# Four-stage fp32 kernel: attention scores in 64-row tiles, softmax denominators by DMA, pipeline through batch ends

## The edit

- q is no longer masked; q and k are stacked with 48 rows (three products of 16), two heads at once in the two halves of 64 partitions each. A score matmul has 48 or 49 rows and a `tile_position` of row 0 or row 64; the mask term stays on 128 rows.
- `ps_s` becomes two pairs of banks. DVE takes the maxima of a whole group in one reduction of 1024 elements. `ps_v` and the projection bank become one each.
- The maxima are no longer negated (the ones row of k is -1) and are turned in two halves; ACT issues the DMAs that place them.
- Denominators: `collect` and `spread` on PE are gone. GpSimd's queue stores rows of denominators to DRAM, loads them as 128x32, and after DVE's reciprocal stores and loads them spread out; four more DMAs merge the two halves of values. Nine DMAs a batch in all.
- The last two `mix_values` of a batch, its last `weigh` and its second `raw` move into the next batch; `normalize` and `project_out` come one batch later.
- Two of POOL's products for the weights go to ACT; the mask term has one operation instead of three. GpSimd's operations are reordered.
- Setup: counts of listed keys come from 64 bf16 one-hot tiles that PE sums with identity matmuls, in place of 64 dependent DVE operations; the block that loaded constants is part of the stage.

```diff
-    q_st = [sb(f"q_st{i}", [P, HEADS, S], F32R) for i in range(2)]
-    k_st = [sb(f"k_st{i}", [P, HEADS // 2, S], F32R) for i in range(2)]
+    st = [sb(f"st{i}", [P, 2, 4, C, S], F32R) for i in range(2)]
-    ps_s = [ps(f"s{b}", [P, 2, S]) for b in range(2)]
-    ps_t = [ps(f"t{b}", [P, 2, S]) for b in range(2)]
-    ps_v = [ps(f"v{half}", [P, C, S]) for half in range(2)]
-    bank0 = ps("bank0", [P, C, S])
-    bank1 = ps("bank1", [P, C, S])
+    ps_s = [ps(f"s{i}", [P, 2, C, S]) for i in range(2)]
+    ps_t = [ps(f"t{r}", [P, C, S]) for r in range(2)]
+    ps_v = ps("v", [P, C, S])
+    bank = ps("bank", [P, C, S])
...
 # GpSimd
+        def denominators(n, par, half):
+            if half == 0:
+                at_least(pool, d_den, n * 16)
+            pool.wait_ge(raw_done, 2 * n + half + 1)
+            pool.dma_start(den_rows[:, half], raw_v[par][half][16 * (1 - half)::32].rearrange("j c s -> j (c s)")).then_inc(d_row, 16)
+        def compact(n):
+            pool.wait_ge(d_row, 32 * (n + 1))
+            pool.dma_start(den[:], den_rows.rearrange("j h (m k) -> (j h m) k", k=32)).then_inc(d_den, 16)
+        def merge(n, par):
+            for j in range(4):
+                pool.dma_start(raw_v[par][0][32 * j + 16:32 * j + 32], raw_v[par][1][32 * j + 16:32 * j + 32]).then_inc(d_merge, 16)
+        def reciprocal_rows(n):
+            pool.wait_ge(rden_done, n + 1)
+            pool.dma_start(r_rows.rearrange("j h (m k) -> (j h m) k", k=32), rden[:]).then_inc(d_r, 16)
+        def spread(n):
+            pool.wait_ge(d_r, 16 * (n + 1))
+            pool.dma_start(r_rep[:].rearrange("p c s -> p (c s)"),
+                           r_rows.rearrange("j h s -> (j h) s").unsqueeze(1).to_broadcast([8, DH, C * S])).then_inc(d_rep, 16)
         def body(n, par, proj, maxi, finish):
             if proj:
                 masks(n + 2, par)
+            if finish:
+                denominators(n - 1, 1 - par, 0)
             if maxi:
                 weights(n + 1, 1 - par)
+            if finish:
+                denominators(n - 1, 1 - par, 1)
             if proj:
-                low_parts(n + 2)
+                low_part(n + 2, par, 0)
             if finish:
-                residual(n - 1)
+                compact(n - 1)
+            if proj:
+                low_part(n + 2, par, 1)
+            if finish:
+                merge(n - 1, 1 - par)
+            if not (isinstance(n, int) and n < 3):
+                residual(n - 3)
+            if finish:
+                reciprocal_rows(n - 1)
+                spread(n - 1)
...
 # VectorE
         def row_max(n, g):
-            for b in range(2):
-                dve.wait_ge(s_done, 2 * (n * GROUPS + g) + b + 1)
-                head = 4 * quad + 2 * b
-                dve.tensor_reduce(neg_max[:, qc, head:head + 2], ps_s[b][:], AX.X, ALU.max, negate=True).then_inc(red_done, 1)
+            dve.wait_ge(s_done, n * GROUPS + g + 1)
+            dve.tensor_reduce(top[:, qc, half].rearrange("p (r j c) -> p r j c", r=2, j=2)[:, :, cc], ps_s[g % 2][:], AX.X, ALU.max)\
+               .then_inc(red_done, 1)
...
 # TensorE, score_rows
-            for b in range(2):
-                if not (isinstance(n, int) and n == 0 and g == 0):
-                    pe.wait_ge(red_done, 2 * (n * GROUPS + g) + b - 1)
-                pe.matmul(ps_s[b][:], ident_bf[:], add_m[par][:, qc].unsqueeze(1).to_broadcast([P, 2, S]), start=True, stop=False)
-                for r in range(2):
-                    slot = 4 * quad + 2 * b + r
-                    ins = pe.matmul(ps_s[b][:, r], q_st[par][0:96, slot, qc * P:qc * P + P],
-                                    k_st[par][0:96, slot // 2], start=False, stop=(r == 1))
+            if not (isinstance(n, int) and n == 0 and g < 2):
+                pe.wait_ge(red_done, n * GROUPS + g - 1)
+            for r in range(2):
+                pe.matmul(ps_s[g % 2][:, r], ident_bf[:], add_m[par][:, qc].unsqueeze(1).to_broadcast([P, C, S]), start=True, stop=False)
+            for c in range(C):
+                for r in range(2):
+                    rows = slice(64 * r, 64 * r + 48)
+                    ins = pe.matmul(ps_s[g % 2][:, r, c], st[par][rows, 0, j, c, qc * P:qc * P + P], st[par][rows, 1, j, c],
+                                    start=False, stop=(c == C - 1), tile_position=(64 * r, 0))
 # TensorE, score_cols
-            for b in range(2):
-                pair = 2 * quad + b
-                pe.matmul(ps_t[b][:], k_st[par][0:97, pair, kc * P:kc * P + P],
-                          q_st[par][0:97, 2 * pair:2 * pair + 2], start=True, stop=True).then_inc(t_done, 1)
+            for c in range(C):
+                for r in range(2):
+                    rows = slice(64 * r, 64 * r + 49)
+                    ins = pe.matmul(ps_t[r][:, c], st[par][rows, 1, j, c, kc * P:kc * P + P], st[par][rows, 0, j, c],
+                                    start=True, stop=True, tile_position=(64 * r, 0))
...
 # TensorE, body
             for g in range(GROUPS):
                 if maxi:
                     score_rows(n + 1, 1 - par, g)
+                if g == 0:
+                    turn_max(n, 1)
+                if g == 5 and maxi:
+                    turn_max(n + 1, 0)
+                score_cols(n, par, g)
                 if g == 0 and proj:
                     project_q(n + 2, par)
                 if g == 1 and proj:
                     project_k(n + 2, par)
-                score_cols(n, par, g)
-                if finish:
-                    if g == 2:
-                        collect(n - 1)
-                    elif g == 3:
-                        spread(n - 1)
-                    elif g == 7:
-                        project_out(n - 1)
-                if maxi and g in (4, 5):
-                    project_v(n + 1, 1 - par, g - 4)
+                if maxi and g in (3, 4):
+                    project_v(n + 1, 1 - par, g - 3)
+                if g in (6, 7) and not (isinstance(n, int) and n < 2):
+                    project_out(n - 2, par, g - 6)
                 if g > 1:
                     mix_values(n, par, g - 2)
-            if maxi:
-                transpose_max(n + 1)
-            mix_values(n, par, GROUPS - 2)
-            mix_values(n, par, GROUPS - 1)
+                elif finish:
+                    mix_values(n - 1, 1 - par, GROUPS + g - 2)
...
 # ScalarE
+        def weight_parts(n, par):
+            act.activation(dense_w[:], off_t[:], ACT.Identity, bias=mix_n[par][:, 1:2], scale=mix_n[par][:, 2:3])
+            act.activation(sparse_w[:], cnt_t[:], ACT.Copy, scale=mix_n[par][:, 0:1]).then_inc(parts_done, 1)
 # setup on VectorE
-        for j in range(K_SPARSE):
-            for k in range(C):
-                if j:
-                    dve.wait_ge(g_step, base + (j - 1) * C + k + 1)
-                dve.scalar_tensor_tensor(out=cnt[:, k], in0=iota[:], scalar=idx_f[:, k, j:j + 1], in1=cnt[:, k],
-                                         op0=ALU.is_equal, op1=ALU.add).then_inc(g_step, 1)
+        for k in range(C):
+            for j in range(K_SPARSE):
+                dve.tensor_scalar(hot[:, j], iota_bf[:], idx_f[:, k, j:j + 1], None, ALU.is_equal).then_inc(hot_done, 1)
```

More of the change, by code:

```diff
@@ L155, in attention_layer, with members @@
     STACK_DMAS = 2 * TERMS * 2
+    CONSTS = ("ident", "iota")
+    def members(g):
+        half, cc, chunk = g // 4, g // 2 % 2, g % 2
+        return half, cc, 2 * half + cc, chunk
     block = ctx.enter_context(nc.Block())
@@ L169, in _ @@
             sp.dma_start(xs[n][:], t["xT"][n].rearrange("(k p) s -> p k s", p=P)).then_inc(d_xs[n], 16)
-        sp.dma_start(msk_u[:, 0], t["mask"].rearrange("(k p) s -> p k s", p=P)).then_inc(d_mask, 16)
-        sp.dma_start(msk_u[:, 1], t["maskT"].rearrange("(k p) s -> p k s", p=P)).then_inc(d_mask, 16)
+        sp.dma_start(msk_u[:], t["maskT"].rearrange("(k p) s -> p k s", p=P)).then_inc(d_mask, 16)
+        sp.wait_ge(zero, 6)
         def stack(n, par, half):
             sp.wait_ge(stack_free[half], n + 1)
[L179 to L182, removed]
+            for done, count, term, first, step in ((hi_done, n + 1, 0, 1, 1), (lo_done, 2 * n + 1, 1, 1, 2), (lo_done, 2 * n + 2, 2, 0, 2)):
+                sp.wait_ge(done, count)
+                for r in range(2):
                     for j in (2 * half, 2 * half + 1):
[L185 to L194, removed]
+                        rows = split[par][64 * r + 16 * j:64 * r + 16 * j + 16, first:first + step + 1:step].bitcast(F32)
+                        sp.dma_start(st[par][64 * r + 16 * term:64 * r + 16 * term + 16, :, j].bitcast(F32), rows)\
+                          .then_inc(d_stack[half][par], 16)
         stack(0, 0, 0)
@@ L277, in residual, with low_part @@
+        def low_part(n, par, i):
+            if i == 0:
+                pool.wait_ge(hi_done, n + 1)
+                if not (isinstance(n, int) and n < 2):
+                    for half in d_stack:
```

(121 more changed lines are left out.)

484 lines of the change are left out of this document (189 added, 295 removed).

## The computation

```python
Q, K, V = (proj(Wq, bq), proj(Wk, bk), proj(Wv, bv))        # 16 heads x 16
lam = 10.0 * exp(-5.0 * u_prev)                              # one per batch
scores = einsum('bhqd,bhkd->bhqk', Q, K) * 0.25
bias = lam * where(prior_mask, 0.0, -1.0)
dense_out = softmax(scores + bias) @ V
# sparse: 32 listed keys per query, a key may be listed several times
s_scores = where(prior_index_mask, einsum(Q, K[idx]) * 0.25, -inf)
sparse_out = softmax(s_scores) @ V[idx]
out = where(lam >= 1, sparse_out, dense_out)                 # one choice per batch
x = x + out @ Wo.T + bo
...                                                          # stages 2, 3 and 4
```

## Where the time went without the edit

| | before |
|---|---|
| median of 3 runs | 2168.57 us (2167.59 to 2168.61) |
| profiled execution, its own time / span | 2169.59 us / 2167.9 us |
| PE busy | 1993.4 us, 92% |
| DVE busy | 1620.8 us, 75% |
| ACT busy | 1220.5 us, 56% |
| POOL busy | 776.8 us, 36% |
| 0 to 925 us: PE, DVE, ACT, POOL busy | 866.82, 781.23, 530.63, 441.86 us |
| 925 to 1480 us (second stage): PE, DVE busy | 485.02, 413.82 us |
| granted TensorE clock, share of full | 0.973 |

### Profiler output for the unedited kernel

The page is one execution under the profiler, slowest core; times in us unless marked ns, Lnnn a source line. Parts: engine busy times, 40 slices in busy tenths (PEclk is TensorE's granted clock), DMA queues, the critical chain, the costliest instruction groups (busy, mean ns, idle before and its releaser), DMA issues. The chain is left out here.

```text
span 2167.9 us, 42832 instructions
## 1 busy us (share of the span) xinstructions
PE 1993.4 (92%) x14158; PEld 1630.0 (75%) x14158; DVE 1620.8 (75%) x2498; ACT 1220.5 (56%) x2588; POOL 776.8 (36%) x589
## 2 busy tenths in 40 slices
PE   3899999999999999939999999999995999999998
PEld 2566666666666666628888788888875999999997
DVE  6788888888888888857777777777763666666664
ACT  1466666666666666534665665656654555555553
POOL 4644444444444444133333433433320111111111
PEclk8999999999999999969999999999997999999998
DMA  3444444444444444210000000000002222222221
GB/s 94 108 109 107 107 107 107 107 107 107 107 107 107 107 107 107 55 29 1 1 0 0 0 0 0 0 0 0 0 0 88 69 71 87 65 87 66 86 70 59
DMA packets 121175, 137.52 MB, mean 63 GB/s; under 512 B 24240, under 2 KB 89776, under 8 KB 121136
## 3 DMA queue, kind: packets, MB, share of 16 engines
q1 hardware_dynamic: 118576, 128.64, 23.1%
q0 software_dynamic: 2560, 8.39, 1.0%
HBM read 48.35 MB, written 8.39 MB: 26 GB/s over the span
## 5 line engine op out<-in xcount | busy, mean ns | idle before, releaser
L366 DVE TENSOR_REDUCE a_neg_max<-a_s 128x2 f32<-128x512 f32 x512 | 328.9, 682 | 122.8 <-PE a_s L613 121.4
L487 ACT ACTIVATE a_e<-a_t 128x512 f32<-128x512 f32 x512 | 281.1, 610 | 228.1 <-PE a_t L626 228.1
L375 DVE SCALAR_TENSOR_TENSOR a_e<-a_e,a_w_t 128x1024 f32<-128x1024 f32 x256 | 373.3, 1467 | 4.0 <-ACT a_e L487 4.0
L613 PE MATMUL a_s<-a_k_st,a_q_st 96*128 96x256 f32 x1024 | 274.8, 379 | 0.0
L898 POOL TENSOR_TENSOR b_decayed<-b_table,b_mod_t 128x1024 f32<-128x1024 f32 x64 | 127.1, 2007 | 270.6 <-ACT b_mod_t L1169 263.3
L613 PEld LDWEIGHTS a_s<-a_k_st,a_q_st 96*128 96x128 f32 x1024 | 203.2, 198 | 13.5
L1705 ACT ACTIVATE c_hid<-c_pH,c_b 128x256 f32<-128x256 f32 x256 | 107.7, 472 | 187.8 <-PE c_pH L1768 187.3
L610 PE MATMUL a_s<-a_add_m,ident_bf 128*128 128x512 bf16 x512 | 201.5, 394 | 8.0 <-POOL a_add_m L254 5.9
L1329 PE MATMUL b_pS<-b_gated_t,b_decayed 128*128 128x256 f32 x768 | 188.7, 389 | 1.2
L626 PE MATMUL a_t<-a_q_st,a_k_st 97*128 97x512 f32 x512 | 177.2, 427 | 2.8 <-DMA a_q_st<-a_max_row 2.0
L642 PE MATMUL a_v<-a_e,a_v_pad 128*32 128x256 f32 x2048 | 163.4, 392 | 4.5 <-DVE a_e L375 2.1
(11 more groups left out here) (262 smaller groups left out, 5629.4 us busy)
## 6 DMA issues: line engine op xcount, KB each, us to landing
a_q_st<-a_q_hi SPq DMA_DIRECT2D x256, 128.0 KB, 2.4
a_k_st<-a_k_hi SPq DMA_DIRECT2D x256, 64.0 KB, 2.0
a_q_st<-a_q_lo SPq DMA_DIRECT2D x128, 128.0 KB, 2.4
a_xs<-in_xT SPq DMA_DIRECT2D x32, 256.0 KB, 2.8
a_k_st<-a_k_lo SPq DMA_DIRECT2D x128, 64.0 KB, 2.1
x_all<-in_xT SPq DMA_DIRECT2D x32, 256.0 KB, 2.7
c_we<-in_we SPq DMA_DIRECT2D x32, 256.0 KB, 2.7
c_key_t<-in_keyT SPq DMA_DIRECT2D x32, 256.0 KB, 3.1
```

What stands on the lines that cost most here:

```text
L366: dve.tensor_reduce(neg_max[:, qc, head:head + 2], ps_s[b][:], AX.X, ALU.max, negate=True).then_inc(red_done, 1)
L375: dve.scalar_tensor_tensor(out=buf[:], in0=buf[:], scalar=BIG, in1=w_t[par][:, kc].unsqueeze(1).to_broadcast([P, 4, S]), op0=ALU.min, op1= ...
L487: act.activation(e[g % E_BUFS][:, 2 * b:2 * b + 2], ps_t[b][:], ACT.Exp).then_inc(exp_done, 1)
L613: ins = pe.matmul(ps_s[b][:, r], q_st[par][0:96, slot, qc * P:qc * P + P], k_st[par][0:96, slot // 2], start=False, stop=(r == 1))
```

## Expected

PE was taken to bound attention, with DVE almost level after, at 22.4 us a batch. 2168.6 - 144 (batches) - 14 (setup) + 10 (last batch) = 2021 us, with a little added 2028 us; range 1975 to 2095 us.

## Timing with the edit

Faster: a run takes 3.5% less time than it did.

The changed kernel takes 2092.70 us (2090.69 to 2094.60) against 2168.59 us before, measured again beside it: a ratio of 0.9651, 95% interval 0.9634 to 0.9667, 76 us less. Forecast were 2028 us, so the direction is right and the gain about half of what was expected.

A forecast was written before the change was run, and what follows sets the result against it.

The forecast's parts named there:

- What bounds the stage: Attention stage: PE sets the pace before, busy 798.64 of 812 us; after the change DVE stands almost level with it.
- TensorE's new stream, 20.9 us: Attention batch: denominators leave PE and 64-row tiles side by side save 3.0 us; PE's work falls to about 20.9 us.
- Weight loads as the danger, "nearer 23": Attention scores: weight loads, twice as many for the columns, might cut into the gain, leaving PE nearer 23 us a batch.
- One or two microseconds of waits: Attention batch: with PE and DVE close and ACT near 18 us, waits between them cost one or two microseconds.
- DVE at 20.3 us: Attention batch: one 1024-element reduction takes about 1.18 us and the combining goes, so DVE needs about 20.3 us.
- Setup, 14 us less: Setup before attention: it loses the 25.42 us count, of which 14 us are credited as saved.
- Ends, 10 us given back: End of attention: a last batch whose denominators go through DRAM gives back about 10 us.
- The later stages stay: Stages after attention: their time was expected to stay as it was.
- GpSimd as the pace, the strongest way to slower: Attention batch: GpSimd's nine DMAs make POOL the pace, some 28 us, ending near 2195 us; slower had chance 0.05.

## Review

### Why the prediction was right in direction and wrong in size

The main cause of the 76 us: TensorE, which set the pace before, has less to do. Its own stream in a batch fell from 26.8 to 23.5 us and the batch from 27.0 to 24.6 us; over the 29 batches from the third on, the first few of which gained more, that is 77 us. Two parts of the change carry this, and neither does it alone. Running two 64-row score tiles side by side is worth 0.46 us in each of eight groups: with the two halves one after the other the kernel took 2175 us, 82 more and 0.2% above the kernel before. Taking the denominators off TensorE frees 3.0 us of its stream; most of that done alone in the old kernel gave only 32 us.

Point by point:

- **What bounds the stage.** The prediction had TensorE as the pace before, and DVE almost level with it after the change. TensorE was the pace, and it did have to wait for DVE soon: with 2.1 us a batch taken from it in the old kernel, only 0.85 us arrived. But those were waits for single results of a DVE that was not full; in the changed kernel it is busy 527 of 612 us.
- **TensorE's new stream, 20.9 us: this step failed.** It measured 23.5 us. The prediction gave a row group 0.70 us, as streaming with a little over; it took 0.90 (8 x 0.20 = 1.6 us a batch). Column groups came to 0.37 rather than 0.33 us (0.3), the projections grew by 0.9 to 1.3 us and the turning of maxima, now in two halves, by 0.3, where no growth was counted. Against that, mixing values took 0.2 us less, and the column groups had cost more before than the 0.47 us that the prediction took. The sum took the halving by tiles and left out what it costs to go between the full array and 64-row tiles. That cost is shown: with one more pass to the mask and back in each group, the halves running one after the other in both kernels, a group took 0.30 us more, 0.15 for each change; with the mask in 64-row tiles as well, one change less, it took 0.19 us less and the kernel 2071 us. The Trainium skill, page TensorEngine Tiling (Array Packing), section Tiling Modes, says that changing the tiling mode drains TensorE; the traces here agree, at 0.15 to 0.19 us a change. The projections' growth lies where such a change does: each v half takes 1.06 us behind a 64-row tile and took 0.96 behind the full array, and the whole difference is in its first matmul, 0.32 us to the next start against 0.22, with 0.215 for the others in both kernels. No run isolates it.
- **Weight loads as the danger, "nearer 23".** The number was near the 23.5 that came, the reason was not the one that the runs support: with the mask in 64-row tiles too, mask and scores cost 0.71 us for about 0.64 of streaming (an estimate: 0.43 for the masks, 0.21 for four score matmuls two at a time), with just as many score weight loads.
- **One or two microseconds of waits.** 1.1 us a batch, the right size by luck, since nearly all of it came from one place the prediction did not see. DVE's normalization, a 0.68 us operation on two SBUF operands, took 2.70 us: it ended only 0.56 us after GpSimd's addition of the residual, which stood behind the issuing of four DMAs, and TensorE waited 1.0 us behind. With those DMAs on SyncE's queue behind the load of x, the addition came earlier, the normalization took 1.76 us, the wait went and the kernel took 2066 us. The Trainium skill, page SBUF — State Buffer, section SBUF: two separate sides, describes an exclusive lock between DVE's operations with two SBUF inputs and GpSimd's that read SBUF, which goes to whichever starts first. The traces agree that the addition holds the normalization: it ends 0.56 us after it, and in the first batch, with the DMA issues and no addition, it took 0.68 us. They don't agree on the order as they list it, since the normalization starts 0.85 us ahead of the addition and is held all the same.
- **DVE at 20.3 us.** 8 x (1.13 + 1.13) + 0.34 + 2.70 = 21.1 us by distances of starts; a group cost 2.26 rather than the 2.40 us of the prediction, and the hold, 2.0 us, was missing.
- **Setup, 14 us less.** 9.7 us. The count now waits for TensorE between its two halves (5.0 us), and the first scores wait for the mask.
- **Ends, 10 us given back.** 5.0 us: 1.4 up to the end of attention and 3.6 before the second stage. The last denominators take two trips through DRAM, in which TensorE stands still for 11 us, but the steps ahead of them got shorter.
- **The later stages stay.** They took 3.3 us more (1220.7 against 1217.4); their code is the same, and the reason is not known.
- **GpSimd as the pace, the strongest way to slower.** It didn't happen: its nine DMAs a batch cost about 0.6 us each to issue and less when four stand together, it is busy 297 of 612 us, and the trips through DRAM fit in the batch that the pipeline gives them.

Two causes, the change of the array between mask and scores and the DMA issues ahead of the addition, account for much of the shortfall of 65 us: with both mended the kernel took 2046 us. The rest, 17 us to the forecast, is not settled; the trace of that kernel shows 0.8 us of idle time a batch and the longer projections.

This is how the tail reads after; each line is a step of the chain from the last denominators to the last projection:

```profile
838.54 0.35 DVE L402 RECIPROCAL a_rden<-a_den 128x32 f32<-128x32 f32 x1 [5.63 <-DMA a_den<-a_den_rows]
839.51 0.58 POOL L280 DMA_DIRECT2D a_r_rows<-a_rden  x1 [0.52 <-issue]
841.86 0.63 POOL L287 DMA_DIRECT2D a_r_rep<-a_r_rows  x1 [1.77 <-DMA a_r_rows<-a_rden]
...
845.38 0.69 DVE L409 TENSOR_TENSOR a_att<-a_raw,a_r_rep 128x512 f32<-128x512 f32 x1 [6.49 <-DMA a_r_rep<-a_r_rows]
846.12 3.78 PE L683 MATMUL a_bank<-a_att,a_wo 128*128 128x256 f32 x8 [11.16 <-DVE a_att L409]
```

### What to carry to other kernels

Price a tiled matmul by its stream and by each change of the array's shape around it: here two 64-row tiles side by side saved 0.46 us a group and each change cost 0.15 to 0.19, so matmuls of one shape belong together. Before work is moved off the busiest engine, look how close the next limit stands: of 2.1 us taken, 0.85 arrived, and of 4.3 us, none. Work moved to an idle engine is not free where something else stands behind it in that engine's list: four DMA issues on GpSimd put off the end of an addition, on which a short DVE operation waited, and cost 26 us; the same DMAs ahead of a load in SyncE's list made the kernel 23 to 30 us slower than the change.

### What the runs showed of the hardware

- A change between the full array and a 64-row tile cost TensorE 0.15 to 0.19 us. The number of rows alone seems to bring one about: a mask of 128 rows and two scores of 48 rows without a tile position took 0.76 us, where 96-row scores in the same order took 0.47.
- Less work on TensorE can bring its clock down. With the mask matmuls left out, its idle time rose from 1.1 to 2.7 us a batch, the granted clock between 88 and 700 us fell from 1.00 to 0.89, eight matmuls that took 0.64 us took 1.05 after a wait, and nothing of 4.3 us a batch was gained. The idle time and the clock took it between them.
- A DVE operation on two SBUF operands was held by an addition on GpSimd, and ended 0.55 to 0.56 us after it: 0.68 us became 1.76 when the addition began 1.1 us ahead of it, and 2.70 when the addition began 0.85 us behind it, after four DMA issues. Beside the DMA issues alone it took 0.68 us. In the kernel before, a weighing on DVE took 2.10 us in place of 1.21 beside a subtraction on GpSimd.
